# Layer 1's diagonal blocks: their transposes issued inside the context stage, and two row tiles' products interleaved round them

### What does this kernel compute?

```
def layer(h, params):
    u = jnp.einsum('bid,bjd->bij', h, h) / temper
    a = jax.nn.softmax(u, axis=-1)
    delta = a * adjacency_matrix
    attn = delta / (jnp.sum(delta, axis=-1, keepdims=True) + 1e-10)
    hl = h @ wl.T + b_l
    hs = h @ ws.T + b_s
    hr = h @ wr.T + b_r
    diag_a = jnp.diagonal(attn, axis1=1, axis2=2)
    ctx = (jnp.einsum('bij,bjd->bid', attn * upper, hl) + diag_a[..., None] * hs
           + jnp.einsum('bij,bjd->bid', attn * lower, hr))
    mean = ctx.mean(-1, keepdims=True)
    var = ctx.var(-1, keepdims=True)
    o = (ctx - mean) / jnp.sqrt(var + LN_EPS) * g + beta
    return (jax.nn.relu(o), None)
```

### What was edited?

The set `DIAG` leaves section D. The transposes of `lower` are issued within K, after the first context tile's other four terms. Then come the four other terms of tile 1, then the diagonal term of tile 0, then that of tile 1; tiles 2 and 3 take theirs at their end. ScalarE and VectorE split the set `DIAG` at the start of their section K, which for both is after section T.

```diff
         if s == "D":
-            return [("D", b, l, i) for i in range(NT + 1) if l in MAXED]
+            return [("D", b, l, i) for i in range(NT) if l in MAXED]
         if s == "K":
-            return [("C", b, l, t) for t in range(NT)]
+            return [("C", b, l, 0)] + [("D", b, l, DIAG)] * (l in MAXED) + [("C", b, l, t) for t in range(1, NT)]
...
-            def split_product(dst, terms, ready=None):
+            def split_product(dst, terms, ready=None, begin=True, end=True):
...
-                        ins = pe.matmul(dst, a, c, start=(k == 0), stop=(k == total - 1))
+                        ins = pe.matmul(dst, a, c, start=begin and k == 0, stop=end and k == total - 1)
...
-                        pairs = [(j, j) for j in range(i, NT)] + [(DIAG, NT + i)] + [(j, NT + j) for j in range(i)]
+                        pairs = [(j, j) for j in range(i, NT)] + [(j, NT + j) for j in range(i)]
...
+                        def diagonal_part(i, dst):
+                            at = slice(i * P, (i + 1) * P)
+                            split_product(dst[:, 0:DX], [(athi[:, DIAG, at], atlo[:, DIAG, at], vhi[:, NT + i, :], vlo[:, NT + i, :])],
+                                          begin=False).then_inc(full["C"].sem, 1)
+
                         if i == 0 and (b, l) == (0, 0):
                             pe.wait_ge(ones_done.sem, ones_done.at(it, 0))
                         split_product(dst[:, 0:DX], [(athi[:, a, cols], atlo[:, a, cols], vhi[:, v, :], vlo[:, v, :])
-                                                        for a, v in pairs], parts_ready if i == 0 else None).then_inc(full["C"].sem, 1)
+                                                     for a, v in pairs], parts_ready if i == 0 else None, end=False)
+                        if i == 0:
+                            first = dst
+                        if i == 1:
+                            pe.wait_ge(dhi_done.sem, dhi_done.at(it, (b, l, DIAG)))
+                            pe.wait_ge(dlo_done.sem, dlo_done.at(it, (b, l, DIAG)))
+                            diagonal_part(0, first)
+                        if i:
+                            diagonal_part(i, dst)
...
-                if s == "D" and l in MAXED:
-                    for i in range(NT + 1):
+                if s in "DK" and l in MAXED:
+                    for i in range(NT) if s == "D" else [DIAG]:
                         act.wait_ge(full["D"].sem, full["D"].at(it, (b, l, i)))
                         act.activation(athi[:, i, :], source_of("D", b, l, i)[:, :], ACT.Copy).then_inc(dhi_done.sem, 1)
...
-                if s == "D" and l in MAXED:
-                    for i in range(NT + 1):
+                if s in "DK" and l in MAXED:
+                    for i in range(NT) if s == "D" else [DIAG]:
                         dve.wait_ge(dhi_done.sem, dhi_done.at(it, (b, l, i)))
                         dve.tensor_tensor(atlo[:, i, :], source_of("D", b, l, i)[:, :], athi[:, i, :].bitcast(F32),
                                           ALU.subtract).then_inc(dlo_done.sem, 1)
```

### Where does the old version spend its time?

One profiled execution on the slowest core, in us unless ns is written; L12 is line 12 of the kernel. 1 busy time (PEld: TensorE's weight loads), 2 busy tenths in 40 slices (PEclk: granted clock), 3 DMA queues, 4 the chain that ended last, 5 costly groups with the idle time before them and its releaser, 6 DMA issues. The chain is left out here.

```text
span 2535.4 us, 39236 instructions
## 1 busy us (share of the span) xinstructions
PE 2483.5 (98%) x14328; PEld 2361.2 (93%) x14328; DVE 1803.0 (71%) x4629; ACT 1068.1 (42%) x2037; POOL 1170.9 (46%) x1249
## 2 busy tenths in 40 slices
PE   7999999999999999999999999999999999999997
PEld 7998899999999999999999989999999999999897
DVE  5686587865878567786678856878568785687746
ACT  4544434444343443434434444444344343444443
POOL 2146751366514564245741556425554255633544
PEclk9999999999999999999999999999999999999999
DMA  6202352122421223222231223302233022431110
GB/s 219 94 17 103 100 165 66 73 66 72 146 66 72 88 81 115 66 91 81 96 108 47 91 81 111 111 29 91 81 126 114 11 91 81 132 108 43 33 60 25
DMA packets 92558, 218.86 MB, mean 86 GB/s; under 512 B 10960, under 2 KB 44240, under 8 KB 92368
## 3 DMA queue, kind: packets, MB, share of 16 engines
q1 hardware_dynamic: 92368, 216.36, 25.0%
HBM read 189.54 MB, written 26.80 MB: 85 GB/s over the span
## 5 line engine op out<-in xcount | busy, mean ns | idle before, releaser
L567 PE MATMUL bank<-whi,hThi 128*128 128x384 f32 x1536 | 520.3, 339 | 3.8 <-ACT e L761 2.0
L567 PE MATMUL bank<-wlo,hThi 128*128 128x384 f32 x1536 | 516.6, 336 | 0.0
L567 PE MATMUL bank<-whi,hTlo 128*128 128x384 f32 x1536 | 516.5, 336 | 0.0
L1218 POOL TENSOR_TENSOR hTlo<-hTf,hThi 128x512 fp32r<-128x512 f32 x147 | 191.5, 1308 | 234.2 <-ACT hTf L804 230.4
L567 PEld LDWEIGHTS bank<-whi,hThi 128*128 128x128 f32 x1536 | 288.8, 188 | 8.3 <-issue 6.2
L567 PEld LDWEIGHTS bank<-wlo,hThi 128*128 128x128 f32 x1536 | 289.0, 188 | 1.4
L567 PEld LDWEIGHTS bank<-whi,hTlo 128*128 128x128 f32 x1536 | 288.7, 188 | 0.0
L808 ACT ACTIVATE vhi<-bank 128x512 fp32r<-128x512 f32 x192 | 113.0, 594 | 362.8 <-PE bank L567 362.8
L567 PE MATMUL bank<-vhi,hThi 128*128 128x256 f32 (+1 forms) x768 | 240.6, 313 | 4.1 <-issue 4.1
L567 PE MATMUL bank<-vhi,hTlo 128*128 128x256 f32 (+1 forms) x768 | 237.5, 309 | 0.0
L567 PE MATMUL bank<-vlo,hThi 128*128 128x256 f32 (+1 forms) x768 | 237.4, 309 | 0.0
(11 more groups left out here) (142 smaller groups left out, 6304.8 us busy)
## 6 DMA issues: line engine op xcount, KB each, us to landing
whi<-w_kept SPq DMA_DIRECT2D x84, 576.0 KB, 3.9
wlo<-w_kept SPq DMA_DIRECT2D x84, 576.0 KB, 5.0
adjT<-in_adj_t_dram SPq DMA_DIRECT2D x16, 1024.0 KB, 7.2
adj<-in_adj_dram SPq DMA_DIRECT2D x16, 1024.0 KB, 9.4
xin<-in_x_dram SPq DMA_DIRECT2D x32, 384.0 KB, 3.3
out_dram<-x SPq DMA_DIRECT2D x32, 384.0 KB, 2.9
wraw<-in_x_t_dram SPq DMA_DIRECT2D x14, 768.0 KB, 9.0
wraw<-x_rows_kept SPq DMA_DIRECT2D x14, 512.0 KB, 4.1
```

The costliest lines, as they stand in the source:

```text
L567: ins = pe.matmul(dst, a, c, start=(k == 0), stop=(k == total - 1))
L1218: pool.tensor_tensor(htlo[b][:, c, :], htf[:, relu_done.index[(b, l, c)] % HRING, :], hthi[b][:, c, :].bitcast(F32), ALU.subtract).then_in ...
```

### What were the times without the change?

| what | before |
|---|---|
| median of the runs | 2536.39 us |
| time of the profiled execution | 2537.16 us |
| its span, with mean granted clock | 2535.4 us, 0.995 |
| TensorE matmuls busy | 2483.5 us (98%) |
| VectorE busy | 1803.0 us (71%) |
| ScalarE busy | 1068.1 us (42%) |
| GpSimd busy | 1170.9 us (46%) |
| TensorE's waits at section D's transposes, all 8 rounds | 4.4 us for `hs`, 8 times, at most 0.7 us |
| starts of the first matmuls of a context tile, graph 0, middle round | 756.61, 756.87, 757.05, 757.22 us |
| starts of the second and third set of section D's transposes, graph 0 | 753.74, 754.29 us |

### Did it help?

| | before | after |
|---|---|---|
| median | 2536.85 us (2535.94 to 2537.51) | 2566.19 us (2565.76 to 2566.94) |
| profiled execution, its span | 2537.16 us, 2535.4 us | 2566.46 us, 2564.7 us |
| mean granted clock | 0.995 | 0.995 |
| TensorE matmuls busy | 2483.5 us | 2484.8 us |

The account below looks back on a forecast made before the run. TensorE, busy 98% of the span, was taken as the bound, with no matmul removed, so only waits could change. Up to 8 x 3.3 = 26 us added, less a sixth for overlap or shrinkage, gave 2558 us, between 2541 and 2571.

Parts of the forecast that it names:

- a 0.5 to 0.7 us gap a round in graph 1: TensorE's wait at graph 1's transposes of `lower`, 0.52 us, plus about 0.2 us among tile 0's terms: all the change could win.
- a read of `hs` that frees a bank: Graph 1: this read ends the 0.52 us wait; with the `lower` transposes gone, the next transposes open that bank and wait too.
- A new wait of 0.6 us in graph 0 for the late split: Graph 0: the diagonal split comes behind ScalarE's T reads, low part to about 761.5 us; TensorE is there at 760.9.
- VectorE's chain starts about 3 us late there, 0.9 us comes back, near 2 us reach graph 1: Graph 0: tile 0 full near 762.1 us, not 759.2; without GpSimd overlap some 0.9 us returns, the rest reaches graph 1's values.
- VectorE comes out of graph 1's contexts 3.3 us late, and layer 2's scores take that over: Graph 1: TensorE starts about 1.8 us late, tile 0 ends later again; VectorE's 3.3 us lateness becomes TensorE's at layer 2's scores.
- A sixth of 26 us (4.3 us): Allowance over all eight rounds for the part of the 8 x 3.3 = 26 us that overlaps or shrinks.
- the sum: Total added TensorE waiting over eight rounds: up to 8 x 3.3 = 26 us, before allowing a sixth for overlap or shrinkage.
- The prediction's way to the other side: VectorE's lateness is absorbed and transposes fill graph 1's 0.5 to 0.7 us gap in all eight rounds: 2531 us; faster 0.07.

### Why the prediction held in size, and what it had wrong

**The main cause.** Each graph's first context tile is complete later, because its last term now follows twelve matmuls of the next tile. VectorE, which waits for that tile, starts its chain of context work 2.9 us late in graph 0 (9.44 us after section D's start in place of 6.59). In that stage 0.9 us of this is won back; the other 1.95 us reach graph 1, whose own late first tile adds to them, and TensorE's scores of layer 2 start 3.5 us late in the middle round. With only the order of the products changed, and all transposes and splits left in place, the kernel took 2554.9 us, 18.0 of the 29.3 us, though TensorE then had no new wait in graph 0 at all. The other 11 us came with the moved transposes. In graph 0 their split stands behind other work of ScalarE, TensorE waits 0.51 us a round for it, and VectorE's chain starts another 0.7 us later. In graph 1 the contexts start no earlier for having the transposes out of the way (5.98 us after section D's start, 5.94 with only the products interleaved), because TensorE waits there for ScalarE's normalised rows and first four splits; the transposes then stand inside the contexts, and VectorE's chain starts 0.55 us later by that.

**Step by step.**

- The change can win only a 0.5 to 0.7 us gap a round in graph 1, and does not. This was right in outcome and wrong in what holds TensorE there. The prediction had the next transposes, those of the T tiles, wait for a read of `hs` that frees a bank. They waited 1.99 us for ScalarE's normalised rows, which they transpose. In the kernel before, ScalarE finished these rows (the row below) at 794.94 us, and the T transposes began at 795.27, behind those of `lower`:

```profile
792.43 2.51 ACT L745 ACTIVATE n<-x,xoff,xroot 128x384 f32<-128x384 f32 x4 [5.60 <-DVE xoff L924]
```

  With the change made for graph 1 alone the T transposes still waited 0.74 us for these rows, and the first context matmul another 0.41 us for ScalarE's splits behind them. So in graph 1 the removed transposes had filled time that TensorE could not have used otherwise, and their time was paid again later, inside the contexts.
- A new wait of 0.6 us in graph 0 for the late split: it was 0.51 us in all eight rounds.
- VectorE's chain starts about 3 us late there, 0.9 us comes back, near 2 us reach graph 1: it was 2.85 us, 0.92 us (its first tile took 2.77 us in place of 3.69), and 1.95 us at graph 1's first value. The 0.9 us is the overlap of one VectorE instruction with GpSimd's low parts of the T tiles, which read two copies in SBUF. The Trainium skill, "SBUF — State Buffer", section "SBUF: two separate sides", says that a VectorE instruction with two SBUF inputs and a GpSimd instruction that reads SBUF take one shared pair of ports in turns, the later one blocked for the whole of the other. The trace agrees: beside GpSimd the instruction with two SBUF inputs took 1.53 us, without it 0.62, and one that reads a PSUM bank kept its 0.60 us beside GpSimd.
- VectorE comes out of graph 1's contexts 3.3 us late, and layer 2's scores take that over: it was 3.5 us in the middle round (0.69 us from graph 1's later start, 2.82 from there to the end of its chain), and TensorE's scores start 3.5 us late. Changing graph 1 alone put the scores' wait in the middle round from 0.36 to 1.46 us and cost 11.2 us; changing graph 0 alone left that wait at 0.34 us and cost 14.9 us. So these are two losses one after the other, each taken up by TensorE.
- A sixth of 26 us (4.3 us) will be absorbed: this was the mis-sized term. Only the first round absorbed anything: the two stages grew by 1.9 us there, by 3.5 to 3.9 us in five rounds, and by 4.5 and 4.6 us in the second and fifth. In these two the granted clock fell to 0.50 for 3.4 us behind the 1.99 us wait, a cost of about 1 us each that the sum did not have. Together this is 29.0 us, and the forecast of 2558 us lay 8 us low, within its range. That 8 rounds x 3.5 us comes so near the total is partly luck, as the two departures nearly cancel.
- Not foreseen at all: the diff interleaves layer 0's products as well. A 0.4 us wait for a split went, and one of 0.3 us for exponentials grew to 1.0 us, but all that lies outside the two stages grew by 0.3 us in total, so it cost next to nothing.
- The prediction's way to the other side, 2531 us if VectorE's lateness were absorbed, needed slack that was not there: cutting about 0.5 us from each of four VectorE instructions of graph 0 took 10.2 us off the kernel before, so it was already late there.

### What carries over to other kernels?

When a group of products is interleaved with the next one's, ask when its reader gets it, not only whether TensorE stays busy: here no product was added, and 12 matmuls of delay (2.1 us) on each graph's first tile cost 18 us over eight rounds. Moving work out of a place where an engine waits gives nothing if the next work there waits for something that is ready no earlier. And before moving a short producer (a split) to a later section of its engine's program, look at what stands ahead of it in that engine's order, and at what runs beside it once it moves.

### What did the runs show of the hardware?

The granted clock of TensorE fell behind waits of about 2 us, and not each time. In the changed kernel TensorE waits 1.97 to 1.99 us at graph 1's T transposes in all eight rounds. In six rounds the clock stayed at 1.00 there; in the second and the fifth it fell to 0.50 (1.2 GHz in place of 2.4) for 3.4 us. In the second round the wait ends at 487.72 us, and the windows of the trace give (busy PE, PEld, DVE, ACT, POOL, then the granted clock, DMA share, GB/s):

```profile
485.00:487.00 2.00, 0.74 (x7) 0.50 (x5) 2.00 (x14) 1.83 (x4) 0.00 (x0) 1.00 1.03 387
487.00:489.00 2.00, 1.28 (x11) 1.28 (x12) 2.00 (x6) 2.00 (x5) 0.00 (x0) 0.96 0.98 394
489.00:491.00 2.00, 1.84 (x7) 1.47 (x6) 2.00 (x4) 2.00 (x6) 0.29 (x1) 0.50 1.04 426
491.00:493.00 2.00, 2.00 (x9) 2.00 (x9) 0.25 (x1) 1.46 (x4) 2.00 (x2) 0.68 0.49 196
```

The context matmuls there took 0.53 us in place of 0.34, and VectorE's context chain of graph 1 started 12.77 us after section D's start, in the middle round 11.80. With only the products interleaved the clock fell once, in the sixth round, behind a wait of 1.91 us. With the split moved ahead of section T, where the wait is 2.25 us and follows one of 0.92 us, it fell in seven of the eight rounds, and the twelve transposes took 2.82 us in place of 1.53; in the same seven rounds it fell a second time, at layer 2's scores, around a wait of 2.3 to 2.7 us. So the slower clock is a second price of such a wait. What decides whether it falls after a wait near 2 us was not separated. The Trainium skill, "TensorE: Matmul & The Clock Gate", section "What's actually happening", lists two states, an idle one at 1.2 GHz and a busy one at 2.4 GHz; the trace agrees, as whole windows stand at 0.50 or 1.00, and the change of level falls inside the windows between.
